# A Mamba layer with an expert feed-forward: the first norm's statistics on ScalarE, one product from GpSimd to VectorE

### Which function is being tuned?

```python
def _layernorm(x, axis=-1, eps=1e-05):
    m = jnp.mean(x, axis=axis, keepdims=True)
    v = jnp.var(x, axis=axis, keepdims=True)
    return (x - m) / jnp.sqrt(v + eps)
...
        xn = _rmsnorm(x, rms_w)
        xr = xn @ W_in
        xs, res = jnp.split(xr, 2, axis=-1)
        # causal depthwise convolution over 4 tokens, then
        xs = jax.nn.silu(jnp.transpose(xc, (0, 2, 1)))
        x_ssm = xs @ W_x
        dt, Bm, Cm = jnp.split(x_ssm, [D_INNER, D_INNER + D_STATE], axis=-1)
        dt = jax.nn.softplus(dt @ W_dt)
        A = -jnp.exp(A_log)
        # h = exp(A dt) * h + dt * Bm * xs ;  y = sum over the states of h * C
        y = y * jax.nn.silu(res)
        out = y @ W_out
        return residual + out
...
    x = x + _L0_attn_ref(_layernorm(x, axis=-1), ...)      # the Mamba part
    x = x + _L0_ffn_ref(_layernorm(x, axis=-1), ...)       # silu(x w1) * (x w3) @ w2, by expert
```

### What was edited?

From the third chunk on, x's statistics are no longer made by VectorE's BN_STATS and BN_AGGR. ScalarE adds up each row (Copy with an accumulator), makes the negative mean, and adds up the squares of x minus the mean (Square with a bias and an accumulator); what these activations write beside the accumulators goes to blocks 0 and 1 of `u` and isn't read. The sums stand behind tiles 17 and 19, the squares behind 21 and 22, the roots behind 23. Tile 21's product of B and u goes from GpSimd to VectorE in all chunks but the first, so that GpSimd makes 13 of 32. GpSimd's small product for the scales is moved from tile 21 to 23 (23 to 26 in the first chunk).

```diff
-    POOL_BU = (1, 4, 7, 10, 11, 14, 17, 18, 21, 22, 23, 24, 27, 29)
+    POOL_BU = (1, 4, 7, 10, 11, 14, 17, 18, 22, 23, 24, 27, 29)
...
 # VectorE's tables
-                     (19, "next", x_stats), (19, "scan", gated(1)), (20, "back", hidden(0)), (20, "back", hidden(1)),
+                     (19, "scan", gated(1)), (20, "back", hidden(0)), (20, "back", hidden(1)),
...
 # ScalarE
+            def x_sums(*bs):
+                def job(c, i):
+                    x_in.wait(e, c)
+                    bup_ok.wait(e, i, before(pool_bu(i), 2 * GPD))
+                    for b in bs:
+                        sums.by(e.activation(u[:, b // 2, b % 2 * D:(b % 2 + 1) * D], xin[:, b, :], ACT.Copy, accum_out=mv[:, b, 0:1]))
+                return job
+
+            def x_mean(c, i):
+                sums.wait(e, c - 2)
+                x1a_ok.wait(e, c - 3)
+                roots.by(e.activation(st[:, c % 3, 2, :], mv[:, :, 0], ACT.Copy, scale=-1.0 / D))
+
+            def x_squares(*bs):
+                def job(c, i):
+                    roots.wait(e, c, 1)
+                    for b in bs:
+                        last = e.activation(u[:, b // 2, b % 2 * D:(b % 2 + 1) * D], xin[:, b, :], ACT.Square, bias=st[:, c % 3, 2, b:b + 1], accum_out=mv[:, b, 1:2])
+                    if NT - 1 in bs:
+                        stats.by(last)
+                return job
...
 # ScalarE's table
-                     (13, "front", bc_read), (14, "back", turned("OXT")), (16, "front", softplus(0)), (17, "back", gate(0, 1)),
-                     (18, "back", gate(2, 3)), (18, "scan", y_read(1)), (19, "back", gate(4)), (19, "back", tails),
-                     (20, "back", gate_silus), (22, "next", rooted), (24, "front", softplus(1)), (25, "front", softplus(2)),
+                     (13, "front", bc_read), (14, "back", turned("OXT")), (16, "front", softplus(0)), (17, "back", gate(0, 1)), (17, "next", x_sums(0, 1)),
+                     (18, "back", gate(2, 3)), (18, "scan", y_read(1)), (19, "back", gate(4)), (19, "back", tails), (19, "next", x_sums(2, 3)),
+                     (20, "back", gate_silus), (21, "next", x_mean), (21, "next", x_squares(0, 1)), (22, "next", x_squares(2, 3)),
+                     (23, "next", rooted), (24, "front", softplus(1)), (25, "front", softplus(2)),
```

More of the change, by code:

```diff
@@ L245, in mamba_moe_layer @@
         roots = Event("roots", 5)
+        sums = Event("sums", NT)
         scales = Event("scales", 1)
@@ L532, in _ @@
                     bu(0, q)
-            table = [(4, "scan", u_of(ND - 1)), (10, "back", back), (21, "next", front), (24, "front", u_of(0)),
+            table = [(4, "scan", u_of(ND - 1)), (10, "back", back), (23, "next", front), (24, "front", u_of(0)),
                      (27, "front", u_of(1)), (29, "front", u_of(2))]
-            table0 = [(3, "late", u_of(1)), (7, "late", u_of(2)), (10, "late", u_of(3)), (23, "next", front),
+            table0 = [(3, "late", u_of(1)), (7, "late", u_of(2)), (10, "late", u_of(3)), (26, "next", front),
                       (27, "front", u_of(0)), (28, "front", u_of(1)), (29, "front", u_of(2))]
@@ L762, in _ @@
             table0 = [(0, "late", fed), (4, "late", dt_of(1)), (5, "late", dt_of(2)), (9, "late", dt_of(3)),
-                      (19, "next", x_stats), (19, "scan", gated(0)), (23, "scan", gated(1)), (27, "front", dt_of(0)),
+                      (19, "scan", gated(0)), (23, "scan", gated(1)), (27, "front", dt_of(0)),
                       (27, "front", dt_of(1)), (29, "front", dt_of(2)), (30, "scan", gated(2)), (30, "front", dt_of(ND - 1))]
@@ L812, in rooted @@
                 mine, eps, eps2 = st[:, c % 3, :, :], consts[:, 0, 0:1], consts[:, 1, 0:1]
[L813 to L816, removed]
+                of = 1.0 if c < 2 else 1.0 / D
+                roots.by(e.activation(mine[:, 0, :], mv[:, :, 1], ACT.Ln, scale=(1.0 + EPS) * of, bias=eps2))
+                roots.by(e.activation(mine[:, 1, :], mv[:, :, 1], ACT.Ln, scale=of, bias=eps))
+                if c < 2:
+                    roots.by(e.activation(mine[:, 2, :], mv[:, :, 0], ACT.Copy, scale=-1.0))
+                roots.wait(e, c, 3)
                 roots.by(e.activation(mine[:, 4:8:3, :], mine[:, 0:2, :], ACT.Exp, scale=-0.5))
@@ L1079, in _ @@
                       (18, "front", convolved(1)), (18, "front", convolved(2)), (19, "front", convolved(3)),
-                      (19, "front", silus_first), (20, "scan", y_read(1)), (20, "front", res(0, 1)), (22, "front", res(2, 3)),
-                      (24, "front", bc_read), (25, "next", rooted), (25, "front", softplus(0)), (27, "front", softplus(1)),
+                      (19, "front", silus_first), (20, "scan", y_read(1)), (20, "front", res(0, 1)), (22, "front", res(2, 3)), (23, "next", x_sums(0, 1)),
+                      (24, "front", bc_read), (24, "next", x_sums(2, 3)), (25, "next", x_mean), (25, "next", x_squares(0, 1)), (26, "next", x_squares(2, 3)),
+                      (26, "next", rooted), (25, "front", softplus(0)), (27, "front", softplus(1)),
                       (27, "scan", y_read(2)), (28, "next", normal), (29, "front", softplus(2)), (30, "front", softplus(ND - 1)),
```

### Where does the old version spend its time?

One profiled execution on the slowest core, in us unless ns is written; L12 is line 12 of the kernel. 1 busy time (PEld: TensorE's weight loads), 2 busy tenths in 40 slices (PEclk: granted clock), 3 DMA queues, 4 the chain that ended last, 5 costly groups with the idle time before them and its releaser, 6 DMA issues.

```text
span 983.5 us, 13018 instructions
## 1 busy us (share of the span) xinstructions
PE 913.5 (93%) x4172; PEld 594.7 (60%) x4172; DVE 900.4 (92%) x966; ACT 732.3 (74%) x1305; POOL 892.1 (91%) x425
## 2 busy tenths in 40 slices
PE   6989989999999999999999999999999998769898
PEld 4545455655765576755856566754766556745765
DVE  5889899899999999999999999999999989999951
ACT  4667877978778878888779877888788785567630
POOL 1498899999999999999999999999999999999920
PEclk9999999999999999999999999999999999779899
DMA  5580154012642049021651038120580027200110
GB/s 175 222 298 22 43 215 173 29 40 100 260 157 67 1 171 343 4 68 59 233 225 43 25 103 340 76 68 12 190 315 21 27 95 277 102 22 3 59 50 21
DMA packets 43476, 116.82 MB, mean 119 GB/s; under 512 B 8592, under 2 KB 27024, under 8 KB 34192
## 3 DMA queue, kind: packets, MB, share of 16 engines
q1 hardware_dynamic: 41552, 115.94, 32.2%
q10 hardware_dynamic: 1856, 0.04, 0.1%
HBM read 110.21 MB, written 5.77 MB: 118 GB/s over the span
## 4 chain that ended last, share of the span: by engine, by line
PE 36%; DVE 36%; ACT 15%; issue 11%; DMA 1%; POOL 0%; DVEq 0%; SPq 0%; ACTq 0%; POOLq 0%
DVE ring L658 25%; PE gbank L1091 19%; DVE ring L643 9%; PE ybank L1154 7%; PE gbank L1105 6%; ACT ebank L787 4%; ACT hb L1020 2%; ACT sres L868 1%; ACT xs L864 1%; ACT L1016 1%; PE gbank L1099 1%; ACT L876 1%; ACT L872 1%; DMA hb<-in_L_attn_W_x_dram 1%; PE gbank L1225 1%
## 5 line engine op out<-in xcount | busy, mean ns | idle before, releaser
L658 DVE TENSOR_TENSOR_SCAN ring<-ebank,state,ring 128x512 f32<-128x512 f32 x512 | 623.7, 1267 | 28.8 <-ACT ebank L787 21.6
L516 POOL TENSOR_TENSOR hc<-ring,c_all 128x1024 f32<-128x1024 f32 x255 | 600.8, 2381 | 14.0 <-DVE ring L658 6.4
L787 ACT ACTIVATE ebank<-dt_,a_neg 128x512 f32<-128x512 f32 x512 | 347.2, 689 | 165.0 <-DVE ring L658 162.5
L1154 PEld LDWEIGHTS ybank<-ident,hc 128*128 128x128 f32 x2048 | 237.8, 144 | 106.5 <-issue 52.0
L1154 PE MATMUL ybank<-ident,hc 128*128 128x128 f32 x2048 | 265.2, 278 | 31.9 <-POOL hc L516 23.2
L502 POOL TENSOR_TENSOR ring<-b_all,u 128x1024 f32<-128x1024 f32 x109 | 259.5, 2381 | 9.9 <-DVE taken L607 9.5
L643 DVE TENSOR_TENSOR ring<-b_all,ubank 128x1024 f32<-128x1024 f32 x145 | 173.4, 1196 | 0.0
L1091 PE MATMUL gbank<-xT,w 128*128 128x512 f32 x320 | 148.1, 597 | 15.2 <-DVE hb L738 12.4
L1091 PE MATMUL gbank<-xT,w_a 128*128 128x512 f32 x256 | 119.1, 602 | 8.3 <-DVE dt_ L632 4.4
L1091 PEld LDWEIGHTS gbank<-xT,w 128*128 128x128 f32 x320 | 57.3, 190 | 82.2 <-issue 56.7
L1091 PE MATMUL gbank<-xs,w_a 128*128 128x512 f32 x224 | 100.8, 593 | 0.7 <-ACT sres L805 0.7
(11 more groups left out here) (146 smaller groups left out, 750.9 us busy)
## 6 DMA issues: line engine op xcount, KB each, us to landing
b_all<-bc_kept SPq DMA_DIRECT2D x32, 1024.0 KB, 6.7
c_all<-bc_kept SPq DMA_DIRECT2D x32, 1024.0 KB, 8.4
w<-in_L_ffn_w_dram SPq DMA_DIRECT2D x16, 640.0 KB, 4.9
w_a<-in_L_attn_W_in_dram SPq DMA_DIRECT2D x7, 1024.0 KB, 4.9
w_a<-wc_kept SPq DMA_DIRECT2D x7, 1024.0 KB, 4.8
w2s<-in_L_ffn_w_dram SPq DMA_DIRECT2D x8, 640.0 KB, 9.4
xin<-in_L_attn_x_dram SPq DMA_DIRECT2D x9, 512.0 KB, 3.6
x<-in_L_attn_x_dram SPq DMA_DIRECT2D x7, 512.0 KB, 6.4
```

The lines of the kernel that those rows point to most:

```text
L516: ch_ok.by(e.tensor_tensor(hc[:, q % HC, :, :], ring[:, q % RING, :, :], c_all[:, n:n + NG, :], ALU.mult))
L658: h_ok.by(e.tensor_tensor_scan(row, ebank[j % 2][:, :], row, initial=state[:, q, n:n + 1], op0=ALU.mult, op1=ALU.add))
L787: e_ok.by(e.activation(ebank[j % 2][:, :], dt_[:, d, :], ACT.Exp, scale=a_neg[:, d, k:k + 1]))
L1154: last = e.matmul(ybank[:, cols(b)], hc[:, q % HC, n, cols(b)], ident[:, :], is_transpose=True, start=(k == 0 and n == 0 and b == 0), stop ...
```

### How fast was the old version?

| | before |
|---|---|
| median of 3 runs | 986.62 us (986.61 to 986.76) |
| profiled execution | 985.27 us, span 983.5 us |
| TensorE matmul busy | 913.5 us, 93% |
| VectorE busy | 900.4 us, 92% |
| GpSimd busy | 892.1 us, 91% |
| ScalarE busy | 732.3 us, 74% |
| chain that ended last, by engine | PE 36%, DVE 36%, ACT 15%, issue 11%, POOL 0% |
| in 446 to 563 us (117 us): PE, DVE, ACT, POOL busy | 114.25, 112.79, 96.04, 116.08 us |

### Did it help?

The kernel now needs 0.77% more time.

The kernel with the change takes 994.27 us (median of four runs, 993.17 to 994.76) against 986.62 us before: a ratio of 1.0077, 95% interval 1.0065 to 1.0089. It is slower by 7.7 us. The profiled execution took 994.41 us, its span 992.6 us against 983.5 us.

What follows compares the result with a forecast made beforehand. The prediction took tile 20's chain of waits through ScalarE as the bound: 1.4 us in five chunks, 7 us, plus 0.6 us per chunk without statistics, minus 1 us in the first, about 7 us together: 993.5 us, range 989 to 999.

Steps and rivals of the forecast that it cites:

- the first cause: Two row sums on ScalarE just ahead of tile 20's exponentials move the gate's Silus later by 1.1 us, paid in full.
- the chain at tile 20: At tile 20 waits run through ScalarE's exponentials, table load and Silus, then VectorE's hidden rows, then TensorE's next products.
- statistics taken from VectorE bring nothing: Around tile 20, VectorE's 1.9 us of statistics fill a stretch it would wait anyway; removing them gives next to nothing.
- the squares fit: The four squares on ScalarE fit between exponentials at tiles 21 and 22.
- the first two sums fall into slack: The first two of eight new ScalarE activations, about 0.55 us each, fall where ScalarE later has slack.
- the term of the two sums: Sums ahead of tile 20's exponentials: 1.1 us, up to 0.6 us for gate's banks or accumulator; 1.4 us in five chunks.
- the chunks without statistics: Chunks making no statistics add about 0.6 us each where VectorE's new product delays the hidden rows.
- the first chunk to give back 1 us: The first chunk gives back about 1 us, set against the added time of the other chunks.
- The rival: GpSimd, almost never idle, paces scans and TensorE's transposes; 2.37 us less in seven chunks, near 975 us; faster: chance 0.12.

### Why was the prediction right, and where it missed?

The forecast was 993.5 us, 989 to 999 us, slower with a chance of 0.80; measured were 994.27 us, and slower. The direction and the first cause came out as forecast. That the size did too is luck: one term was too large, and the other main cause was not in the sum.

**The main cause.** Two row sums were put on ScalarE between its read of TensorE's tail product and the gate's Silus. They take 0.81 us, and everything behind waits for those Silus: the hidden rows on VectorE, then TensorE's up and down products. The time between the convolution's and the gate's table loads rose from 36.94 to 37.77 us in five chunks, 4.15 us in all. With these two sums as the only addition to the kernel before, at this place and in those chunks, it took 994.12 us, as long as with the whole change. The second half of the loss hangs on the first: TensorE waits 2.62 us instead of 1.79 us for the first hidden row, and behind that wait it was granted 1.2 GHz instead of 2.4 GHz for a stretch in three of five chunks, 1.5 us each, 4.5 us. With TensorE kept busy by products of zeros in that wait, and all else as after the change, the sums' 0.83 us a chunk stayed, the half clock was gone, and the kernel took 988.69 us.

The place of the sums explains the time of this kernel, but no free place was found. With the two sums behind the gate's Silus, and the squares and roots a tile later, the time between those table loads fell back to 37.1 us (37.4 us in one chunk), and the kernel still took 992.82 us: a scan now waited 0.69 us for a delayed exponential, the product on VectorE delayed the hidden rows by 0.48 us, and three half-clock stretches remained.

**Right: the chain at tile 20.** The prediction said that it runs through ScalarE, and that sums put ahead of the Silus go to its full account. That is what both the trace and the kernel with only these sums show.

**Right: statistics taken from VectorE bring nothing.** Most of their 1.9 us turned into waiting for TensorE's transposed y (1.61 us where it was 0.21 us); another 0.3 us is a scan at tile 18 that now waits for an exponential. With the sums added, VectorE waited 1.38 us for the Silu with the statistics still on it, and 1.37 us with the statistics gone and the product left on GpSimd.

**Right: the squares fit, and the first two sums fall into slack.** The first two delay that scan at tile 18, but VectorE then waits for the transposed y all the same. Giving the sums and squares of the whole change to ScalarE, with the product left on GpSimd, took 994.16 us, as much as two sums alone. More than those two the slack did not hold: with all four sums behind tile 17 the kernel took 997.05 us.

**Mis-sized: the term of the two sums.** The delay of the Silus by two sums was put at 1.1 us a chunk, and at 1.4 us with up to 0.6 us for the gate's banks or an accumulator. It measured 0.83 us. The nearest row, 588 ns for an activation of 128x256 with its scale and bias from memory, was too long for a Copy of 412 ns, and even with the accumulator's read (190 ns, about half of it overlapped) one sum takes 0.40 us of the engine. So five chunks of it are 4.15 us and not 7 us.

**Missed: the clock.** The sum had no term for what a longer wait does to TensorE's clock. That was 4.5 us in chunks 1 to 5 (counted from 0), as large as the term that it had (4.15 us), and the total was near only because the first term was too large. The Trainium skill, in "TensorE: Matmul & The Clock Gate", Part 1, says that the default state is throttled and that activity releases the throttle. The trace agrees: with the wait filled by products of zeros, the stretch behind it had 2.4 GHz in all five chunks.

**Missed: the chunks without statistics.** The last two chunks, which make no statistics, were said to add about 0.6 us each where the product delays the hidden rows, and the first chunk to give back 1 us. The product did lengthen TensorE's wait in both, to 2.27 us, but cost 0.4 us in the first of the two only, and only where half clock followed: 105.3 us between the gates' table loads of those two chunks in the three kernels that fell to half clock there, 104.9 us in the kernel with the product moved alone, which had the same wait and full clock, and in the kernel before. At the end of the last chunk, where GpSimd had been working without a pause and the chain of waits ran over it for 4.8 us, the product gave 1.1 us back. With the product back on GpSimd both were gone. The first chunk gave back nothing: from its table load at 108 us (after: 110 us) to the next one it took 70.6 us before and after.

**The rival was wrong.** GpSimd, nearly without idle time, was said to be the strongest case for a faster kernel, at 975 us. With the product moved alone, the kernel took 990.28 us. An engine can be busy throughout and not set the time: before, the chain of waits had 0% of its length on GpSimd, rounded, and of the 2.37 us taken from it in each of seven chunks, 1.2 us came back, once, at the very end.

**What stays open.** Why the same wait is followed by the half clock in some chunks and not in others. Over chunks 1 to 5, waits of 1.79 us were followed by it in none of five chunks, waits of 2.27 us in two of five in each of three kernels, waits of 2.62 us in three of five in each of three kernels, in different chunks each time. These counts come from one profiled execution of each kernel. That of the kernel before took 985.27 us, and others of the same kernel took up to 987.40 us; whether those had such stretches isn't shown. The spread of single times of one kernel (993.17 to 994.76 us after, 993.64 to 997.54 us with four sums behind tile 17) was not traced to it either.

### What carries over to other kernels?

Before work is moved off a busy engine, look at what that engine waits for right behind it. If it waits for another engine, nothing is won there, and what the move puts between that other engine's own last wait and its result is paid in full. In a pipelined kernel, follow a new delay to TensorE as well, and ask whether TensorE's wait grows, since behind a longer wait the same matmuls may run at half clock (here 7.11 us instead of 5.42 us for twelve). Moving such work along the same engine need not help: with the sums in two other places on ScalarE the kernel took 992.8 and 997.1 us. And if a wait of TensorE can't be avoided, try to fill it with harmless products: that was worth 5.6 us of 994 us here.

### What did the runs show of the hardware that was not expected?

- TensorE, 93% busy over the kernel, still fell to half clock behind waits of 2.3 to 2.6 us: in two or three chunks of five, and in none behind 1.8 us. The twelve matmuls behind it took 7.11 us instead of 5.42 us. What that cost the kernel depended on the place: 1.2 to 1.7 us in chunks 1 to 5, 0.4 us in chunk 6, and nothing visible in chunk 7, whose end was 47.3 us with it and 47.5 us without.
- With six products of zeros in that wait (2.85 us of TensorE), the clock stayed at 2.4 GHz behind it in all five chunks.
- An activation of ScalarE with an accumulator shows as two instructions: the activation of 128x256 (412 ns for Copy, 493 ns for Square) and a read of the accumulator (190 ns), of which about half overlaps what stands beside it; two sums took 0.81 us.
